# The last eight indirect additions of an expert layer, issued batch by batch

## The edit

The additions of the last eight jobs (24 to 31, all of pair 1) are each issued as two indirect DMAs of 64 rows, one for each batch of the pair. Each batch has a semaphore of its own, so an addition waits for the one before it of the same batch. The row numbers of the second batch are in partitions 64 to 127 of `rows1`; the change writes them once more, into a tile `rows_last` of 64 partitions, with one more VectorE operation. Before the first of the sixteen, GpSimd waits for the eight earlier additions of pair 1 as it did.

```diff
+            self.rows_last = self.sb("f1.rows_last", [K1, E1], U32, over)
...
             dve.tensor_tensor(self.pr.rows1[at, q, :], u_row[at, own], self.pr.diff_picked[at, own], ALU.add).then_inc(self.rows_made, 1)
+        if q:
+            dve.tensor_tensor(self.pr.rows_last[:], u_row[at, own], self.pr.diff_picked[at, own], ALU.add).then_inc(self.rows_made, 1)
...
+    HALVES = 8
...
+        self.half_added = [sem(f"half_added{h}") for h in range(2)]
...
                 if n == 0:
                     pool.wait_ge(choice.x_written, 32 * (q + 1))
-                reach(pool, ex.added[q], 16 * n)
+                reach(pool, ex.added[q], 16 * (min(n, E1 - ex.HALVES) if q else n))
+                if k >= JOBS1 - ex.HALVES:
+                    for h in range(2):
+                        reach(pool, ex.half_added[h], 16 * (n - E1 + ex.HALVES))
+                        if h and n == E1 - ex.HALVES:
+                            pool.wait_ge(choice.rows_made, 5)
+                        rows = pr.rows_last[:, e:e + 1] if h else pr.rows1[0:K1, 1, e:e + 1]
+                        pool.indirect_dma_start(y_out.rearrange("b s d -> (b s) d"), bass.IndirectOffsetOnAxis(ap=rows, axis=0),
+                                                yo[K1 * h:K1 * (h + 1), 1, n % OUT, :], None, compute_op=ALU.add
+                                                ).then_inc(ex.half_added[h], 16)
+                    return
                 pool.indirect_dma_start(y_out.rearrange("b s d -> (b s) d"),
                                         bass.IndirectOffsetOnAxis(ap=pr.rows1[:, q, e:e + 1], axis=0),
                                         yo[:, q, n % OUT, :], None, compute_op=ALU.add).then_inc(ex.added[q], 16)
...
-            for q in range(2):
-                pool.wait_ge(ex.added[q], 16 * E1)
+            pool.wait_ge(ex.added[0], 16 * E1)
+            for h in range(2):
+                pool.wait_ge(ex.half_added[h], 16 * ex.HALVES)
```

## The computation

```python
logits = jnp.einsum('bsd,de->bse', x, Wg) + bg
probs = jax.nn.softmax(logits, axis=-2)
pv = jnp.transpose(probs, (0, 2, 1))
vals, idx = jax.lax.top_k(pv, 64)                 # 64 rows of each batch, for each expert
tok = x[bidx, idx]
h = jax.nn.relu(jnp.einsum('bekd,edo->beko', tok, w1) + b1b)
h = jax.nn.relu(jnp.einsum('bekd,edo->beko', h, w2) + b2b)
h = jnp.einsum('bekd,edo->beko', h, w3) + b3b
out = h * vals[..., None]
outputs = jnp.zeros((B, S, O), x.dtype).at[bidx, idx].add(out)
...
x = x + outputs
```

## Where the time went without the edit

| | before |
|---|---|
| median of 3 executions, us | 1074.16 (1073.64 to 1076.38) |
| the profiled execution's own time, us | 1075.77 |
| span of its trace, us | 1074.0 |
| TensorE matmul, busy share of the span | 92% |
| VectorE, busy share | 66% |
| ScalarE, busy share | 47% |
| GpSimd, busy share | 47% |
| share of the chain that ended last: TensorE | 64% |
| share of that chain: the additions' DMA | 2% |

### One profiled run, no edit

One profiled execution on the slowest core, in us unless ns is written; L12 is line 12 of the kernel. 1 busy time (PEld: TensorE's weight loads), 2 busy tenths in 40 slices (PEclk: granted clock), 3 DMA queues, 4 the chain that ended last, 5 costly groups with the idle time before them and its releaser, 6 DMA issues.

```text
span 1074.0 us, 19917 instructions
## 1 busy us (share of the span) xinstructions
PE 992.5 (92%) x7304; PEld 897.8 (84%) x7304; DVE 707.0 (66%) x1561; ACT 508.0 (47%) x1104; POOL 508.6 (47%) x559
## 2 busy tenths in 40 slices
PE   8799999799999999999999799999999999699940
PEld 5699989687899999999999699998998999599940
DVE  3688978894768566676744677876876889682210
ACT  4666657542434333243322555667657656254410
POOL 1477858595020010011000376775775776637852
PEclk9999999899999999999999799999999999899975
DMA  9000002200220120202200010100200206484532
GB/s 309 2 2 2 2 1 79 79 2 1 79 79 9 71 80 0 78 0 79 79 8 1 1 60 1 41 2 2 79 2 2 79 2 204 149 255 84 112 47 24
DMA packets 49943, 58.73 MB, mean 55 GB/s; under 512 B 5048, under 2 KB 46144, under 8 KB 49856
## 3 DMA queue, kind: packets, MB, share of 16 engines
q1 hardware_dynamic: 43712, 49.17, 13.6%
q0 software_dynamic: 6144, 8.39, 4.5%
HBM read 44.97 MB, written 12.58 MB: 54 GB/s over the span
## 4 chain that ended last, share of the span: by engine, by line
PE 64%; DVE 6%; POOL 4%; DMA 2%; issue 2%; ACT 1%; POOLq 0%; DVEq 0%
PE banks L1505 15%; PE banks L1488 15%; PE banks L929 9%; PE banks L951 9%; PE banks L1909 4%; DMA out<-f1.yo,f1.rows 2%; PE banks L941 2%; PE banks L1919 2%; PE banks L764 2%; POOL f0.acc L1737 1%; PE banks L772 1%; POOL f0.scaled L1734 1%; DVE f1.idx L505 1%; PE banks L939 1%; PE banks L456 1%
## 5 line engine op out<-in xcount | busy, mean ns | idle before, releaser
L1582 ACT ACTIVATE f0.hid<-banks,f0.b 128x512 f32<-128x512 f32 x128 | 87.9, 687 | 239.4 <-PE banks L1488 231.0
L1505 PE MATMUL banks<-f0.w_hi,f0.h_hi 128*128 128x256 f32 x512 | 146.8, 287 | 1.6 <-DVE f0.h_lo L1636 1.6
L1505 PE MATMUL banks<-f0.w_lo,f0.h_hi 128*128 128x256 f32 x512 | 143.7, 281 | 0.0
L1505 PE MATMUL banks<-f0.w_hi,f0.h_lo 128*128 128x256 f32 x512 | 143.7, 281 | 0.0
L1634 DVE CAST f0.h_hi<-f0.hid 128x512 fp32r<-128x512 f32 x128 | 59.1, 462 | 116.8 <-ACT f0.hid L1582 116.5
L1284 POOL TENSOR_TENSOR a1.pT_lo<-a1.pT,a1.pT_hi 128x640 fp32r<-128x640 f32 x64 | 100.6, 1572 | 70.6 <-ACT a1.pT L1048 70.6
L929 PE MATMUL banks<-g_hi,xT_hi 128*128 128x308 f32 x384 | 124.7, 325 | 1.1 <-DVE xT_lo L1129 1.0
L167 POOL TENSOR_TENSOR wait_carry<-one 128x1 f32<-128x1 f32 x35 | 7.9, 225 | 246.2 <-DVE f0.xn L1617 133.0
L929 PE MATMUL banks<-g_hi,xT_lo 128*128 128x308 f32 x384 | 118.7, 309 | 0.0
L929 PE MATMUL banks<-g_lo,xT_hi 128*128 128x308 f32 x384 | 118.5, 309 | 0.0
L1278 POOL TENSOR_TENSOR a1.en<-a1.ex,a1.rc 128x512 f32<-128x512 f32 (+1 forms) x128 | 88.5, 713 | 39.6 <-DVE a1.rc L1157 37.2
(11 more groups left out here) (240 smaller groups left out, 2726.7 us busy)
## 6 DMA issues: line engine op xcount, KB each, us to landing
stage<-f_w SPq DMA_DIRECT2D x16, 1024.0 KB, 6.9
f1.w<-f_w SPq DMA_DIRECT2D x30, 256.0 KB, 4.4
x_res<-x_in SPq DMA_DIRECT2D x4, 1024.0 KB, 12.3
out<-x_res SPq DMA_DIRECT2D x4, 1024.0 KB, 4.9
xn_rows<-f1.xn SPq DMA_DIRECT2D x4, 1024.0 KB, 4.9
f1.w_kv<-f_w SPq DMA_DIRECT2D x9, 256.0 KB, 6.3
f1.w_x<-f_w SPq DMA_DIRECT2D x6, 256.0 KB, 8.3
f1.w_last<-f_w SPq DMA_DIRECT2D x6, 256.0 KB, 6.2
```

Source lines behind the costliest of these rows:

```text
L1505: mm = pe.matmul(y_of(i, t), ht[:, i % RING, bass.ts(t, P)], w2_of(wt, j, f), start=(f == 0 and n == 0 and t % 2 == 0), stop=(f == FT - 1 ...
L1582: act.activation(hid[:, i % 2, :], h_bank[i % 2][:], ACT.Gelu, bias=b1[:, j, f:f + 1]).then_inc(gelu_done, 1)
```

## On the chip

Run time stayed within half a per cent, down by 0.31%.

The changed kernel takes 1071.92 us (median of 20 executions, 1069.62 to 1075.63), beside 1075.28 us (20 executions, 1072.64 to 1078.97) of the kernel before. The ratio is 0.9969, with a 95% interval from 0.9959 to 0.9979: 3.4 us less, and between 2.3 and 4.4 us by the interval. The profiled execution took 1071.57 us by its own time, with a span of 1069.8 us.

What follows compares the result with a forecast made beforehand. The prediction took a serial run of the last eight additions as the bound: seven shorter periods save 4.6 us, the last second half costs 0.9 us, so 3.7 us come off the end, giving 1070.4 us, range 1066.5 to 1075.6.

Steps and rivals of the forecast that it cites:

- The period: Last eight additions of pair 1: from 4.50 us to near 3.85 us each, so seven periods save 4.6 us.
- What bounds the tail: From 1032 us on: TensorE busy 1.09 of 34 us; seven periods of the last eight additions take 31.5 us.
- The start of the eight: First of the last eight additions, at 1032.86 us: unmoved, since first halves still wait for eight earlier additions of pair 1.
- 0.7 us of wake-up: In each of the two chains: 0.7 us from a landing until the next issue, part of every period.
- the transfer itself: DMA engines, about 1.1 us for each addition: falls by about 0.5 us if the halves spread over all 16.
- the descriptors of 64 rows: GpSimd's part of issuing a half: estimated at 1.2 us, beside 1.55 us for a whole addition.
- The stagger: Last job at the end: its second half starts about 1.5 us after its first.
- The price at the end: Last second half: starts about 1.5 us late, less 0.6 us for its shorter landing, a loss of 0.9 us.
- GpSimd as the limit: Both chains share GpSimd: it alone asks for 3.7 us a period if 64 rows cost as much as 128.
- The added operation on VectorE: One more VectorE operation, lying where TensorE sets the pace: costs nothing.

## Review

### Why the prediction was right, and where its terms missed

The kernel became 3.4 us faster; 3.7 us were forecast, at 1070.4 us, and 1071.92 was measured. The cause is that a batch's chain of additions got shorter: a 64-row transfer lands 3.1 us after its issue where one of 128 rows takes 3.7, and with a semaphore for each batch the second half overlaps with the first. The period of the last eight additions, from one to the next, went from 4.50 to 3.86 us, seven times 0.64 us or 4.5 us, and 1.65 us of that went back at the end. When each first half had to wait for both halves of the job before, with the 64-row transfers kept, the period was 5.63 us and the kernel took 1083.44 us.

Most of the 1.5 us between the forecast and the measured time comes from where the forecast started: it was counted down from the median of three executions of the kernel before, 1074.16 us, and the median of 20 is 1075.28. The prediction gave a chance of 0.54 to a gain of over 0.3% and 0.30 to a change within 0.3%; the measured 0.31%, with an interval from 0.21% to 0.41%, doesn't decide between these two.

What bounds the tail. The prediction said that in the last 40 us nothing computes and that a serial run of eight additions ends last, at 4.50 us each. That held: in the kernel before and in two variants of it that leave this run alone, it is 41.1 to 41.3 us from the first of the eight to the end. With the additions in halves it is 38.3 us, and 38.5 in a variant that also exchanged the last waits. The start of the eight was said to stay where it is, as it waits for the earlier additions. The rows agree and show more: in the kernel before, the additions of the same pair are 4.5 us apart already from 1023.77 us on, and at 1032.86 us, when the 25th addition starts, VectorE has written 31 of the 32 results. The profile names the 31st result as what the 25th addition waited for, and by the program it can't be. So what the end waits for reaches further back than the last eight additions, and there it doesn't run through TensorE; how far back, no run shows.

The period. It was put at 0.7 us of wake-up, the time from a landing to the next issue, and 3.15 us to landing, 3.85 us in all; measured were 0.77, 3.1 and 3.86 us. Halving the bytes gave the 0.5 us that was expected for the transfer itself: with the descriptors taken off, a landing fell from 3.7 - 1.55 = 2.15 to 3.1 - 1.42 = 1.7 us. The DMA engines' busy time for one transfer fell alike, by the estimate from 1.0 to 0.6 us. The two halves don't lengthen each other's landing: with the second half of every addition left out, the first still took 3.1 us.

The Trainium skill's page "DMA: Bandwidth & Descriptors", section "Anatomy of one DMA — SWDGE (gpsimd) path", gives a fixed 2.0 us and then the bytes at 436 GB/s for a transfer; by that, an estimate, 64 KB less would save 0.15 us. The accumulating transfers of this case saved three times that, and the measurement decides.

The term that was mis-sized: the descriptors of 64 rows. The prediction took 1.2 us, and they took 1.42, beside 1.55 for 128 rows and 1.32 for 32. A quarter of the rows costs 85% of the time. That the landing still came near the forecast's 3.15 us is in part luck. The prediction's own terms add up to less: 1.2 us of descriptors and, behind them, 3.75 - 1.55 - 0.5 = 1.7 us, which is 2.9 us. It gave no reason for the 0.25 us above that, and they made good what the descriptors lacked, 0.22 us. The stagger, by which the second half is issued after the first, had no such allowance: it became 1.42 + 0.30 = 1.72 us and not 1.5. The same section of the Trainium skill says that many descriptors can be emitted before their cost shows. These three durations agree in so far as rows add little, but they do add: 0.10 us from 32 rows to 64, and 0.13 us from 64 to 128.

The price at the end. The prediction had 0.9 us: the stagger of 1.5 less 0.6 for the last landing, which is shorter. This was the term furthest off: it was 1.65 us. The stagger explains 0.2 us of the miss. The rest is that the shorter landing brought nothing: from the last landing to the end of the span it was 5.7 to 5.8 us in the kernels with a single last transfer, and 6.4 to 6.5 in all that end on two halves. Exchanging the last two waits left it at 6.4 us, and a third wait added to the kernel before left that at 5.7 us. Its cause stays open.

GpSimd as the limit. The prediction saw that both chains share GpSimd, which would ask for 3.7 us a period if an issue of 64 rows cost as much as one of 128. The changed kernel's trace seems to say so, as its chain runs through GpSimd in nearly every row. GpSimd is not the limit: two issues with the gaps of an issue that waits for nothing ask for 2 x (1.42 + 0.30) = 3.44 us, and with the second half left out altogether, GpSimd's work halved, the period was 3.95 us and a landing the same 3.1 us. The first half of a job lands just as GpSimd finishes with the second, both 3.1 us after the first half's issue, and a chain that looks for the latest of two near-equal ends names either. With 32 rows in each half, single periods of 3.53, 3.57 and 3.68 us followed landings of 2.7, 2.8 and 2.9 us.

The added operation on VectorE, which writes the row numbers of the second batch. It was said to cost nothing. With the tile and this operation alone added to the kernel before, the ratio to it was 1.0009, with an interval from 0.9994 to 1.0024, which shows no cost and allows one of up to 2.6 us; the operation is 0.23 us long at 964 us, and in the changed kernel's profile nothing waits for it.

The traces alone would have misled about the size: their spans differ by 4.2 us. Of these, 1.35 us are ahead of the first of the eight additions, where the eight profiled kernels differ by up to 3.7 us, with or without the halves. From the first addition on, the change is worth 4.50 - 1.65 = 2.85 us, which lies in the interval of the timed runs (2.3 to 4.4 us).

### What to carry to other kernels

Where a tail is a series of transfers that must land one after another, its period is the landing plus the wake-up, and more streams with an order of their own help only if each stream's transfers also get shorter or fewer: here each still needed eight transfers, and with 64-row transfers in one order the period rose to 5.63 us. Ask first what part of a landing shrinks with its size, and count the stagger of the last transfer once against it. Where two things end within 0.1 us of each other, as a landing and GpSimd's descriptors do here, the chain of waits names one of them by chance; take one away before believing it.

### What the runs showed of the hardware

- GpSimd's time for an accumulating indirect DMA is nearly fixed: 1.55 us for 128 rows of 1 KB, 1.42 for 64, 1.32 for 32. The plain gather of 128 rows took 0.99 us, and the additions issued between such gathers 1.59 us.
- From issue to landing the same three took 3.7, 3.1 and 2.8 us, and two of 64 rows that overlap take no longer than one alone (3.1 us both).
- From a landing to the next issue that waited for it, GpSimd takes 0.75 us in the kernel before and 0.77 to 0.78 with the halves, of which 0.71 are shown as "issue"; an issue that waits for nothing follows after 0.30 us. In the kernel before and in three of the variants (second batch left out, both wait for both, tile alone) one gap of the series was 1.02 us in place of 0.71; no row says why.
- The end of the span came 5.7 to 5.8 us after the last landing where one transfer was last, and 6.4 to 6.5 us where two halves were.
